# Moving the four loads of the residual x from SP's DMA queue, among the ternary weights, to ACT's DMA queue at its beginning

**Profile.** One profiled execution on the slowest core, in us unless ns is written; L12 is line 12 of the kernel. 1 busy time (PEld: TensorE's weight loads), 2 busy tenths in 40 slices (PEclk: granted clock), 3 DMA queues, 4 the chain that ended last, 5 costly groups with the idle time before them and its releaser, 6 DMA issues.

```text
span 1056.3 us, 11499 instructions
## 1 busy us (share of the span) xinstructions
PE 923.6 (87%) x4248; PEld 455.2 (43%) x4248; DVE 697.8 (66%) x974; ACT 534.7 (51%) x669; POOL 335.5 (32%) x205
## 2 busy tenths in 40 slices
PE   8996387699799989989996798797877999999996
PEld 4553233244344435434453454353333444444442
DVE  1582578589889889999959886778976131141146
ACT  5553444577487658748744556386665022112210
POOL 0443313354736544454345400232332012002100
PEclk9998698899899989999998898898988999999999
DMA  9920440000001001010000000000000000000002
GB/s 350 418 93 1 191 132 0 1 28 16 13 12 44 28 0 54 29 54 1 28 1 27 1 1 1 27 2 26 1 1 0 1 1 1 40 1 1 40 1 80
DMA packets 9991, 46.10 MB, mean 44 GB/s; under 512 B 1488, under 2 KB 2256, under 8 KB 7120
## 3 DMA queue, kind: packets, MB, share of 16 engines
q1 hardware_dynamic: 9360, 44.33, 11.2%
q10 hardware_dynamic: 576, 1.05, 0.3%
HBM read 41.18 MB, written 4.19 MB: 43 GB/s over the span
## 4 chain that ended last, share of the span: by engine, by line
PE 42%; DVE 23%; POOL 9%; DVEq 8%; issue 8%; ACT 7%; DMA 2%; SPq 1%; POOLq 0%; ACTq 0%
PE bank L949 11%; PE bank L1073 11%; PE bank L958 10%; DVE big L1270 9%; DVEq L1271 6%; PE bank L1030 5%; ACT big L637 3%; DVE sring L1254 3%; POOL x_nat L508 2%; POOL big L457 2%; DMA x_nat<-x_nat_in 2%; DVE stats L1172 2%; ACT x_nat L617 2%; PE bank L903 1%; POOL x_nat L446 1%
## 5 line engine op out<-in xcount | busy, mean ns | idle before, releaser
L1270 DVE SCALAR_TENSOR_TENSOR big<-big 128x1408 f32<-128x1408 bf16 (+1 forms) x168 | 307.4, 1830 | 17.2 <-ACT big L637 13.9
L949 PE MATMUL bank<-x_reg,big 128*128 128x512 f16 x1040 | 253.4, 392 | 21.6 <-ACT big L582 13.7
L637 ACT ACTIVATE big<-big 128x1408 bf16<-128x1408 f32 (+1 forms) x180 | 241.8, 1358 | 23.5 <-DVE big L1270 13.1
L958 PE MATMUL bank<-x_reg,big 128*128 128x512 f16 x1040 | 243.0, 380 | 0.6 <-ACT sring L645 0.6
L484 POOL TENSOR_TENSOR attn<-sring,attn 128x512 f16<-128x512 f32 x64 | 110.5, 1727 | 197.8 <-ACT attn L653 183.9
L949 PEld LDWEIGHTS bank<-x_reg,big 128*128 128x128 fp8e4 (+1 forms) x1040 | 104.6, 101 | 154.0 <-issue 33.2
L1254 DVE SCALAR_TENSOR_TENSOR sring<-bank,u_sc,sring 128x512 f32<-128x512 f32 x108 | 81.0, 750 | 130.0 <-PE bank L958 110.0
L958 PEld LDWEIGHTS bank<-x_reg,big 128*128 128x128 fp8e4 (+1 forms) x1040 | 102.0, 98 | 124.9 <-issue 2.2
L1030 PE MATMUL bank<-big,attn 128*128 128x512 fp8e4 x512 | 128.9, 398 | 13.2 <-POOL attn L484 10.5
L645 ACT ACTIVATE sring<-bank,g_sc 128x512 f32<-128x512 f32 x108 | 73.4, 680 | 124.5 <-PE bank L949 110.2
L550 POOL TENSOR_TENSOR attn<-sring,attn 128x512 f16<-128x512 f32 x24 | 31.5, 1312 | 199.9 <-ACT attn L667 199.9
(11 more groups left out here) (126 smaller groups left out, 948.2 us busy)
## 6 DMA issues: line engine op xcount, KB each, us to landing
big<-w_in SPq DMA_DIRECT2D x18, 704.0 KB, 4.2
big<-gate_T_in SPq DMA_DIRECT2D x4, 1024.0 KB, 11.5
big<-up_T_in SPq DMA_DIRECT2D x4, 1024.0 KB, 21.7
x_nat<-x_nat_in SPq DMA_DIRECT2D x4, 1024.0 KB, 22.7
big<-down_T_in SPq DMA_DIRECT2D x4, 1024.0 KB, 19.7
x_reg<-x_T_in SPq DMA_DIRECT2D x3, 1024.0 KB, 19.7
out<-x_nat SPq DMA_DIRECT2D x3, 1024.0 KB, 3.9
attn<-w_in SPq DMA_DIRECT2D x2, 704.0 KB, 4.7
```

The lines of the kernel that those rows point to most:

```text
L637: act.activation(nrel[m % 2][:, 0:w], nraw[s % 2][:, 0:w], ACT.Relu, scale=BIG, bias=-BIG * float(BOUNDS[k])).then_inc(nf.rel, 1)
L949: m = pe.matmul(gate_ps(n)[:, :], w, x, start=(i == 0), stop=(i == len(ops[0]) - 1))
L958: m = pe.matmul(up_ps(n)[:, :], w, x, start=(i == 0), stop=(i == len(ops[1]) - 1))
L1270: STT(out=acc, in0=r, scalar=float(STEPS[k]), in1=acc, op0=ALU.min, op1=ALU.add).then_inc(nf.stt, 1)
```

**Old kernel.**

| what | value |
|---|---|
| time, median of 3 runs (lowest, highest) | 1059.31 us (1057.94, 1059.38) |
| time of the profiled execution | 1058.07 us |
| its span | 1056.3 us |
| PE busy | 923.6 us, 87% |
| DVE, ACT, POOL busy | 697.8, 534.7, 335.5 us |
| DMA busy tenths in the first six of 40 slices | 9 9 2 0 4 4 |
| GB/s in them | 350, 418, 93, 1, 191, 132 |
| loads of x_nat | 4, 1024.0 KB each, 22.7 us from issue to landing (median) |
| loads of gate, up, down chunks | 12, 1024.0 KB each, 11.5, 21.7, 19.7 us |

**Task.**

```python
def attn(x, Wqkv, bqkv, Wo, bo):                    # per batch
    q, k, v = split(einsum('bsc,cf->bsf', x, Wqkv) + bqkv)
    a = softmax(einsum('bqd,bkd->bqk', q, k) / sqrt(128))
    return einsum('bqd,dc->bqc', einsum('bqk,bkd->bqd', a, v), Wo) + bo

def bitlinear(x, w, scale):
    thr = mean(abs(w)) * 0.7
    return einsum('bsd,od->bso', x, sign(w) * (abs(w) > thr) * scale)

def ffn0(x): return bitlinear(silu(bitlinear(x, gate)) * bitlinear(x, up), down)   # hidden 2048
def ffn1(x): return (silu(x @ dq(w1).T) * (x @ dq(w2).T)) @ dq(w3).T               # NF4, hidden 1376

x = layernorm(x + attn(x, L0)); x = layernorm(x + ffn0(x))
x = layernorm(x + attn(x, L1)); x = layernorm(x + ffn1(x))
```

**Change tried.** SP no longer issues the four loads of `x_nat`. ACT issues them as its fifth to eighth instruction, right behind the four quarters of `xT[0]`, on its own DMA queue. The loads, their sizes, their targets and the semaphores `s_xn[b]` are the same, and so is the order of the other loads on SP.

```diff
-            def load_x(b):
-                sp.dma_start(x_batch(b).rearrange("p (t f) -> p t f", t=TT), io["xn"][b]).then_inc(s_xn[b], 16)
...
             sp.dma_start(wo, io["wo"][0]).then_inc(s_w0, 16)
-            load_x(0)
             load_raw(6)
             load_xT(2)
             load_raw(7)
...
             load_raw(8)
             load_raw(9)
-            load_x(1)
             load_raw(10)
             load_xT(3)
             load_raw(11)
-            load_x(2)
-            load_x(3)
...
         def _(act):
             for kt in range(KT):
                 act.dma_start(xT[0][:, kt, :], io["xT"][0][:, kt, :]).then_inc(s_xT0[kt], 16)
+            for b in range(B):
+                act.dma_start(x_batch(b).rearrange("p (t f) -> p t f", t=TT), io["xn"][b]).then_inc(s_xn[b], 16)
```

**Predicted.** The prediction took saturated DMA engines and gate chunk 3, whose sum releases POOL's first all-reduce, as the bound: 1059.3 + 9 = 1068.3 us. It predicted 1068 us, range 1064 to 1071.5, with slower at 0.92.

**After the run.** The edit cost 0.76% of the run time.

The changed kernel took 1066.96 us (median of 5 runs, 1064.63 to 1069.81), the kernel before 1059.31 us (median of 5 runs, 1057.94 to 1060.11). The ratio is 1.0076, 95% interval 1.0055 to 1.0096: slower by 8 us. The profiled execution has a span of 1064.2 us, 7.9 us more than before.

What follows compares the result with a forecast made beforehand.

Steps and rivals of the forecast that it cites:

- The DMA engines are full, so nothing comes earlier for free.: DMA engines, first 60 us: saturated at 426 GB/s, share 1.01, so the change brings no bytes earlier without making others later.
- x is not waited for: POOL's 8.14 us gap: the gate-chunk rounding behind it does not read x, so loading x early gains nothing.
- The last gate chunk is waited for and moves by about 9 us: Gate chunk 3: lands near 32 instead of 22.7 us, its sum ends near 34, POOL's order moves about 9 us.
- Equal shares of the two queues: Two DMA queues: if shared equally, x (4.19 MB) is through at about 28 us, delaying chunk 3 by nearly 9.8 us.
- Attention of batch 1 moves in step: Attention of batch 1: its transposed x moves as much as POOL's order, about 9 us.
- A fixed gap behind each all-reduce: POOL behind the first two all-reduces: idle gaps of 8.14 and 8.41 us are a fixed cost the change leaves.
- Nothing behind gives the shift back: From POOL's order through the first network to the end: nothing is timed from outside, so the 9 us shift reaches the end.

**Why the prediction was right, and which of its steps were off.**

The main cause of the measured outcome: with all four loads of x early on ACT's queue, 4.19 MB share the saturated DMA engines with the gate chunks, the last gate chunk lands 9 us later, and its sum releases POOL's first all-reduce at 34.10 instead of 25.22 us. POOL's fixed order of work carries that to the start of the first network, and the kernel took 1066.96 us instead of 1059.31 (ratio 1.0076, 1.0055 to 1.0096). Two runs show it from both sides. With the same four loads on the same queue, begun only when the last gate chunk had landed, the all-reduce was at 25.93 us and the ratio 1.0006 (0.9993 to 1.0020). With x early, but the transposed x of batch 1 loaded ahead of the gate chunks and ACT's work for attention put ahead of its sums, PE's work for the first two batches was back near its old place, the all-reduce was at 35.02 us, and the ratio was 1.0079. So POOL's late start alone is enough for the loss; what attention late alone would cost was not tried.

- **The DMA engines are full, so nothing comes earlier for free.** Right from 10 us on: 424 GB/s after, 426 before, in 15 to 20 us. From 5 to 10 us there was some room, 315 GB/s before against 393 after. By 15 us 0.3 MB more had been moved, which by my estimate at 424 GB/s is 0.7 us of the 9.8 us that the forecast had for the bytes of x.
- **x is not waited for, though the profile names its load as what ended an 8.14 us wait of POOL.** Right. With x of batch 0 alone moved early, it landed near 11.5 us and the gap was 8.14 us again, and the time did not fall (2.0 us slower). It is POOL's own time behind the all-reduce; the threshold had been finished at 29.96 us, 3.8 us ahead of the first rounding, where the prediction had 3 us or so. What told it beforehand was the order of POOL's work: the instruction behind the gap rounds a gate chunk and does not read x, and a gap as long (8.41 us) stands behind the next all-reduce, where the profile names no load.
- **The last gate chunk is waited for and moves by about 9 us.** Right: it landed at 31.9 us instead of 23.1, its sum was forecast to end near 34 us, and the all-reduce came at 34.10. With only 1.05 MB moved ahead of the chunk, worth 2.5 us by the same rate, the all-reduce came 2.9 us later and the kernel was slower by 2.0 us (0.8 to 3.3).
- **Equal shares of the two queues.** This step was off for the early loads. By equal shares x would have been through at about 28 us; it was through at about 24.1 us (the last load issued at 4.8 us, the longest landing 19.3 us), and the first gate chunk came only at 21.73 us. The queues shared equally by packets and not by bytes: from 8 to 14 us each moved 318 packets, but ACT's queue moved 2.26 MB with them and SP's 0.12 MB, because the small loads of biases (rows of 24 and 512 bytes) stood ahead of the gate chunks while x came in packets of 8 KB. With gate chunks at the head, from 16 to 20 us, it was 0.81 MB against 0.89. It did not matter for the sum, because what counts there is only that x was through before the last gate chunk. With the loads of x issued at 13 us instead, both queues held packets of 8 KB and did share equally (3.83 against 3.75 MB from 17 to 35 us): the last gate chunk landed at about 29.1 us, where 30 was forecast.
- **Attention of batch 1 moves in step.** Right, by 8.4 us: its q and k began at 29.82 instead of 21.38 us. Its transposed x landed at 29.5 us (issued at 6.4, 23.1 us to landing) instead of 20.5. A second reason was missed, which alone would have made PE about as late: ACT takes the sum of chunk 0 ahead of q of batch 0 in its order, so PE stood from 17 us, waited 7.37 us for q, and was done with the scores only at 30.0 us. It added nothing to the loss: with both reasons removed and POOL's start still late the kernel took as long.
- **A fixed gap behind each all-reduce.** Not quite fixed: behind the first it was 9.51 us instead of 8.14, behind the second 7.13 instead of 8.41. These two differences nearly cancel. The gap ahead of the second all-reduce, which the prediction did not speak of, was 0.9 us shorter, 5.60 instead of 6.54 us; with it the 8.9 us at the first all-reduce became 8.0 us at the up roundings and 7.9 us in the span. The forecast of 9 us was 1 us high for this.
- **Nothing behind gives the shift back.** Right from the up roundings on: they were 8.0 us later, the bias sums of batches 2 and 3 7.9 us, and the span was 7.9 us longer. In the single execution with 1.05 MB moved the 2.9 us at the all-reduce were 1.3 us at those bias sums, by shorter gaps of POOL.

**What to carry to other kernels.**

Where the DMA engines are saturated, a second queue makes no bandwidth: issuing a load early there is the same as putting its bytes ahead of everything that lands meanwhile, so first find the load whose landing is really waited for and keep all else behind it. Two queues here took turns packet by packet, so the queue with small packets at its head got almost no bytes meanwhile. A load that the profile names as the end of a wait need not be the cause: look whether the instruction that starts reads it, and whether the same gap stands elsewhere without it. An engine with a fixed order of work hands a late start on to all that comes behind it, where the idle time it shows in between is its own and no wait for others that could take up the delay.

**What the runs showed of the hardware.**

- Two DMA queues with work took turns packet by packet: 318 packets against 318 from 8 to 14 us with x early, 516 against 515 from 17 to 35 us with x issued at 13 us. The bytes followed from the packets' sizes: 2.26 against 0.12 MB in the first case, 3.83 against 3.75 MB in the second.
- Loads issued on ACT's queue while SP's was full began to move only 3 to 4 us later: issued from 13.01 us on, their first packet moved at 16.4 us; issued from 23.81 us on, at 27.3 us.
- POOL stands still on both sides of a partition all-reduce between ordinary work, and at the end of these gaps nothing is left to wait for: ahead of the second one 5.60 to 6.54 us in the six traces, behind it 6.92 to 8.41 us, behind the first 7.71 to 9.51 us. Ahead of the first one, for which POOL had long been idle, there is no such gap: it starts 0.13 us behind the end of its input (34.10 against 33.97 us with x early). The Trainium skill (GPSIMD Engine Reference, "2.1 Instruction dispatch") gives approximately 6 us for the first call to freshly loaded code; the gap ahead of the second all-reduce is of that size, 5.60 to 6.54 us here. That code is loaded in it, no run here shows.
- The gap behind the second all-reduce was by and large the shorter the later it began, against the end of the loads at about 59 us in all: 8.41 us from 53.5 us on, 8.38 from 54.1, 7.54 from 56.1, 7.83 from 58.8, 6.92 from 62.2, 7.13 from 62.8. Behind the fourth all-reduce, when no loads ran, it was 6.90 to 7.69 us. That the running loads lengthen it is suggested by this and not shown; no run changed them alone.
- After PE had been busy for 1.98 us of 15 to 20 us and 0.64 us of 20 to 25 us, its granted clock was 0.65 in 20 to 25 us and 0.67 in 25 to 30 us, that is in part at the lower level of 1.2 GHz; the scores took 5.63 us instead of 3.60. In the run with the transposed x of batch 1 and ACT's work for attention put first, PE was busy for 9.52 of the 10 us from 14 to 24 us, and the clock stayed at 1.00 in them.
